# Order and number of semaphore waits, and the place of the branch's condition load, in a four-stage transformer block stack

## What was changed

Where a step has several waits, their order is changed; waits that an earlier step of the same engine has already made are dropped; `value_load` of the condition is made once per front step, ahead of the step's first wait, and the waits of the branch stand inside its arms. Left out below: the same reordering in `values`, in the `tail` steps of TensorE and ScalarE, ahead of the q projection, and in `normalise`.

```diff
@@ -541,18 +541,18 @@
 
             def wide(b):
                 def turn_input():
+                    e.wait_ge(sem["x0_made"], b + 1)
                     if b:
                         e.wait_ge(sem["act_narrow"], 3 * b)
                         e.wait_ge(sem["act_deep"], 9 * b)
-                    e.wait_ge(sem["x0_made"], b + 1)
                     turned(WIDE, x_nat).then_inc(sem["x0_turned"], 1)
 
                 def wide_in(m2):
-                    e.wait_ge(sem[f"dma_raw{m2}"], 16 * (b + 1))
                     if m2 == 0:
                         e.wait_ge(sem["x0_copied"], b + 1)
                     else:
                         e.wait_ge(sem["wide_gelu"], 8 * b + 2 * m2)
+                    e.wait_ge(sem[f"dma_raw{m2}"], 16 * (b + 1))
                     for n in range(2):
                         for k in range(K):
                             cs = slice(k * H + n * P, k * H + (n + 1) * P)
@@ -560,9 +560,9 @@
                     last.then_inc(sem["wide_in"], 1)
 
                 def wide_out(m2):
+                    e.wait_ge(sem["wide_gelu"], 8 * b + 2 * m2 + 2)
                     if m2 == 0 and b:
                         e.wait_ge(sem["dve_sum2"], T * b)
-                    e.wait_ge(sem["wide_gelu"], 8 * b + 2 * m2 + 2)
                     for t in range(T):
                         for n in range(2):
                             cs = slice(K * H + n * H, K * H + (n + 1) * H)
@@ -592,20 +592,20 @@
             def front(b):
                 def branch_in():
                     xa = [(xa_hi[:, k, :], xa_lo[:, k, :]) for k in range(K)]
-                    low = sem["x1_lo"], b + 1
-                    e.wait_ge(sem["x1_hi"], b + 1)
-                    c = e.value_load(idx[0:1, 1, b:b + 1])
+                    high, low = (sem["x1_hi"], b + 1), (sem["x1_lo"], b + 1)
                     with e.If(c == 2):
+                        e.wait_ge(*high)
                         for i in range(2):
                             to_turned(BANK[f"deep{i}"], "w1_sr", SR, 2 * P * i, xa, low).then_inc(sem["pe_deep"], 1)
                     with e.Else():
                         with e.If(c == 1):
+                            e.wait_ge(*high)
                             to_turned(BANK["narrow"], "w1_tsr", H, 0, xa, low).then_inc(sem["pe_narrow"], 1)
                         with e.Else():
+                            e.wait_ge(*high)
                             to_turned(BANK["narrow"], "w1_nr", H, 0, xa, low).then_inc(sem["pe_narrow"], 1)
 
                 def branch_middle():
-                    c = e.value_load(idx[0:1, 1, b:b + 1])
                     with e.If(c == 2):
                         e.wait_ge(sem["dve_deep"], 3 * b + 2)
                         ins = [(hid[:, s, 0, n, :], hid[:, s, 1, n, :]) for s in range(2) for n in range(2)]
@@ -615,23 +615,29 @@
 
                 def branch_out():
                     ins = [(hid[:, 0, 0, n, :], hid[:, 0, 1, n, :]) for n in range(2)]
-                    e.wait_ge(sem["branch_seeded"], b + 1)
-                    c = e.value_load(idx[0:1, 1, b:b + 1])
+
+                    def narrow_ready():
+                        e.wait_ge(sem["dve_narrow"], b + 1)
+                        e.wait_ge(sem["act_narrow"], 3 * b + 3)
+                        e.wait_ge(sem["branch_seeded"], b + 1)
+
                     with e.If(c == 2):
                         e.wait_ge(sem["act_deep"], 9 * b + 9)
+                        e.wait_ge(sem["branch_seeded"], b + 1)
                         to_natural(SUM_F, "w3_sr", 0, ins, (sem["dve_deep"], 3 * b + 3), start=False).then_inc(sem["branch_done"], 1)
                         e.sem_inc(sem["pe_narrow"], 1)
                     with e.Else():
-                        e.wait_ge(sem["act_narrow"], 3 * b + 3)
-                        e.wait_ge(sem["dve_narrow"], b + 1)
                         with e.If(c == 1):
+                            narrow_ready()
                             to_natural(SUM_F, "w2_tsr", 0, ins, start=False).then_inc(sem["branch_done"], 1)
                         with e.Else():
+                            narrow_ready()
                             to_natural(SUM_F, "w2_nr", 0, ins, start=False).then_inc(sem["branch_done"], 1)
 
+                c = e.value_load(idx[0:1, 1, b:b + 1])
+                e.wait_ge(sem["y1_made"], b + 1)
                 if b:
                     e.wait_ge(sem["v_made"], 2 * b)
-                e.wait_ge(sem["y1_made"], b + 1)
                 turned(BANK["y1"], y_nat).then_inc(sem["y1_turned"], 1)
                 yield
                 if not b:
@@ -666,12 +672,14 @@
 
                 def scores(h):
                     g, par, u = h // 2, h % 2, u0 + h
-                    if not u:
-                        e.wait_ge(sem["dve_eye"], 1)
-                    e.wait_ge(sem["mask_made"], b + 1)
-                    e.wait_ge(sem[f"dma_stack{2 * g // NPAIR}"], 48 * (b + 1))
                     if u:
                         e.wait_ge(sem["max_made"], 2 * u)
+                    else:
+                        e.wait_ge(sem["dve_eye"], 1)
+                    if h == 0:
+                        e.wait_ge(sem["mask_made"], b + 1)
+                    if h % 8 == 0:
+                        e.wait_ge(sem[f"dma_stack{h // 8}"], 48 * (b + 1))
                     mm(pS[:, :, :], eye_bf[:, :], mask_add[:, b % 2, :, :], True, False)
                     for t in range(T):
                         last = mm(pS[:, t, :], q_stack[:, g, par, t * P:(t + 1) * P], k_stack[:, g, :], False, True)
@@ -679,22 +687,23 @@
 
                 def turn(h):
                     u = u0 + h
-                    if u:
-                        e.wait_ge(sem["exp_made"], u)
                     for t in range(T):
                         e.wait_ge(sem["subtracted"], T * u + t + 1)
+                        if u and t == 0:
+                            e.wait_ge(sem["exp_made"], u)
                         for k in range(K):
                             last = e.transpose(pX[:, k, t * P:(t + 1) * P], bias_ring[:, u % NBIAS, t, k * P:(k + 1) * P], ident[:, :])
                     last.then_inc(sem["turned"], 1)
 
                 def values(q):
 
+                    e.wait_ge(sem["exp_made"], 4 * q + 4)
                     if q:
                         e.wait_ge(sem["ctx_copied"], q)
                     else:
                         e.wait_ge(sem["dve_zeros"], 1)
-                    e.wait_ge(sem["exp_made"], 4 * q + 4)
-                    e.wait_ge(sem["v_made"], 2 * (q // 4 + 1))
+                    if q % 4 == 0:
+                        e.wait_ge(sem["v_made"], 2 * (q // 4 + 1))
                     for k in range(K):
                         for i in range(4):
                             last = mm(pC[32 * i:32 * i + HD + 1, 0, :], v_aug[:, q // 4 % 2, k, 4 * (q % 4) + i, :],
...
@@ -807,9 +817,9 @@
                         act(gelu_out[:, m2 % 2, n, :], pD[:, WIDE, n, :], ACT.Gelu,
                             bias=chosen[:, b % 2, 2 * m2 + n:2 * m2 + n + 1]).then_inc(sem["wide_gelu"], 1)
 
+                e.wait_ge(sem["x0_turned"], b + 1)
                 if b:
                     e.wait_ge(sem["wide_in"], 4 * b)
-                e.wait_ge(sem["x0_turned"], b + 1)
                 act(flat(x0[:, :, :]), flat(pD[:, WIDE, :, :]), ACT.Copy).then_inc(sem["x0_copied"], 1)
                 yield
                 for m2 in range(NM):
@@ -827,24 +837,31 @@
 
                 def narrow():
                     e.wait_ge(sem["pe_narrow"], b + 1)
+                    hid_free()
                     gelu_and_hi(BANK["narrow"], 0, 0, [chosen[:, b % 2, M + n:M + n + 1] for n in range(2)], "act_narrow", 3 * b)
 
                 def deep(i):
                     name, first = (("L2_cond_b1_sr", 0), ("L2_cond_b1_sr", 2), ("L2_cond_b2_sr", 0))[i]
                     e.wait_ge(sem["pe_deep"], 3 * b + i + 1)
+                    if i == 0:
+                        hid_free()
+                    if i == 2:
+                        e.wait_ge(sem["dve_deep"], 3 * b + 1)
                     gelu_and_hi(BANK[f"deep{i}"], i % 2, i % 2, [col(name, first + n) for n in range(2)], "act_deep", 9 * b + 3 * i)
 
+                c = e.value_load(idx[0:1, 1, b:b + 1])
                 e.wait_ge(sem["y1_turned"], b + 1)
                 if b:
                     e.wait_ge(sem["branch_done"], b)
                 act(flat(xa_hi[:, :, :]), flat(pD[:, BANK["y1"], :, :]), ACT.Copy).then_inc(sem["x1_hi"], 1)
                 yield
-                if b:
-                    e.wait_ge(sem["dma_spill"], 96 * b)
-                e.wait_ge(sem["wide_out"], 4 * b + 4)
-                if not b:
-                    e.wait_ge(sem["dve_cols"], 1)
-                c = e.value_load(idx[0:1, 1, b:b + 1])
+                def hid_free():
+                    if b:
+                        e.wait_ge(sem["dma_spill"], 96 * b)
+                    e.wait_ge(sem["wide_out"], 4 * b + 4)
+                    if not b:
```

(44 more changed lines are left out.)

## What the kernel has to compute

```python
x = rotate_pairs(x, theta, phi)                                  # stage 0
h = gelu(x @ Wi[expert] + bi[expert])                            # stage 1, 256 -> 1024
x = layernorm(x + h @ Wo[expert] + bo[expert]) * gamma[expert] + beta[expert]
if c == 2:   out = gelu(gelu(x @ w1_sr + b1) @ w2_sr + b2) @ w3_sr + b3   # stage 2, c = condition
elif c == 1: out = gelu(x @ w1_tsr + b1_tsr) @ w2_tsr + b2_tsr
else:        out = gelu(x @ w1_nr + b1_nr) @ w2_nr + b2_nr
x = layernorm(x + out) * gamma + beta
y = layernorm(x) * (1 + scale(t)) + shift(t)                     # stage 3
q, k, v = heads(y @ Wq + bq, y @ Wk + bk, y @ Wv + bv)           # 16 heads of 16
p = softmax(where(mask, -inf, q @ k.T / 4 + fside))              # fside: 16 x 256 x 256 per sequence
y = y + (p @ v) @ Wo + bo
h = layernorm(y) * g2 + beta2
x = y + gelu2(h @ W1 + b1) @ W2 + b2                             # 256 -> 1024 -> 256
```

## The kernel as it stood

| | before |
|---|---|
| time, median of 3 runs | 2075.09 us (2072.59 to 2075.19) |
| span of the profiled execution | 2069.5 us |
| TensorE busy | 1921.3 us, 93% |
| VectorE busy | 1590.7 us, 77% |
| ScalarE busy | 1376.7 us, 67% |
| GpSimd busy | 252.4 us, 12% |
| chain that ended last | TensorE 76%, VectorE 12%, issue 5%, ScalarE 4%, DMA 1% |
| mean granted TensorE clock | 0.985 |

### One profiled run, no edit

The page is one execution under the profiler, slowest core; times in us unless marked ns, Lnnn a source line. Parts: engine busy times, 40 slices in busy tenths (PEclk is TensorE's granted clock), DMA queues, the critical chain, the costliest instruction groups (busy, mean ns, idle before and its releaser), DMA issues.

```text
span 2069.5 us, 43614 instructions
## 1 busy us (share of the span) xinstructions
PE 1921.3 (93%) x14354; PEld 1676.1 (81%) x14354; DVE 1590.7 (77%) x5373; ACT 1376.7 (67%) x2210; POOL 252.4 (12%) x361
## 2 busy tenths in 40 slices
PE   5789999999999999999999999999999999999786
PEld 4668888888888888888888888888888888788676
DVE  4577877787887788887777888778888877877774
ACT  3376677677667677767767767766776776666443
POOL 1111111011111011111001111101111110111100
PEclk9799999999999999999999999999999999999998
DMA  6655555665565566654555655556665546653450
GB/s 221 202 172 167 187 153 158 186 203 182 183 178 148 156 202 192 196 181 154 154 187 183 195 172 179 164 174 201 189 196 181 177 146 177 216 159 118 133 153 11
DMA packets 222311, 356.12 MB, mean 172 GB/s; under 512 B 29523, under 2 KB 120147, under 8 KB 222068
## 3 DMA queue, kind: packets, MB, share of 16 engines
q1 hardware_dynamic: 222068, 352.99, 56.0%
HBM read 294.12 MB, written 58.79 MB: 171 GB/s over the span
## 4 chain that ended last, share of the span: by engine, by line
PE 76%; DVE 12%; issue 5%; ACT 4%; DMA 1%; ACTq 0%; SPq 0%; POOL 0%; DVEq 0%; POOLq 0%
PE pD L471 51%; PE pX L687 11%; PE pS L471 9%; DVE bias_ring L1178 4%; PE pC L471 3%; DVE bias_ring L975 3%; PE pC L709 1%; DVE x_nat L972 1%; ACT L777 1%; DVE crossed L972 1%; ACT gelu_out L777 1%; ACT probs L777 1%; ACT hid L777 1%; DVE res L978 0%; DVE y_nat L978 0%
## 5 line engine op out<-in xcount | busy, mean ns | idle before, releaser
L1178 DVE CUSTOM_DVE_ANT_0 bias_ring<-pS,bias_ring 128x256 f32<-128x256 f32 x1024 | 389.5, 418 | 200.3 <-PE pS L471 197.4
L777 ACT ACTIVATE probs<-pX 128x512 f32<-128x512 f32 x512 | 304.6, 595 | 225.1 <-PE pX L687 222.8
L777 ACT ACT_TABLE_LOAD x341 | 437.5, 1283 | 18.9 <-PE pD L471 12.0
L687 PE MATMUL pX<-ident,bias_ring 128*128 128x128 f32 x2048 | 321.2, 280 | 61.4 <-DVE bias_ring L975 49.3
L687 PEld LDWEIGHTS pX<-ident,bias_ring 128*128 128x128 f32 x2048 | 228.9, 141 | 147.2 <-issue 95.9
L975 DVE TENSOR_SCALAR bias_ring<-bias_ring,row_max 128x256 f32<-128x256 f32 x1024 | 321.8, 357 | 18.3
L471 PE MATMUL pS<-k_stack,q_stack 96*128 96x256 f32 x1024 | 304.5, 379 | 0.0
L471 PE MATMUL pD<-x,raw 128*128 128x256 f32 x1024 | 246.4, 384 | 3.0 <-ACT gelu_out L777 1.0
L471 PE MATMUL pD<-raw,gelu_out 128*128 128x256 f32 x1024 | 237.6, 379 | 0.0
L471 PEld LDWEIGHTS pS<-k_stack,q_stack 96*128 96x128 f32 x1024 | 197.9, 193 | 19.8
L471 PEld LDWEIGHTS pD<-x,raw 128*128 128x128 f32 x1024 | 188.2, 191 | 31.8 <-issue 9.7
(11 more groups left out here) (148 smaller groups left out, 3663.4 us busy)
## 6 DMA issues: line engine op xcount, KB each, us to landing
bias_ring<-in_fside SPq DMA_DIRECT2D x512, 256.0 KB, 4.4
raw<-in_experts SPq DMA_DIRECT2D x128, 512.0 KB, 4.7
q_spill<-hid SPq DMA_DIRECT2D x96, 256.0 KB, 3.4
k_spill<-hid SPq DMA_DIRECT2D x96, 256.0 KB, 3.4
q_stack<-q_spill SPq DMA_DIRECT2D x128, 192.0 KB, 4.3
k_stack<-k_spill SPq DMA_DIRECT2D x64, 384.0 KB, 5.6
norm<-in_expert_rows SPq DMA_DIRECT2D x32, 384.0 KB, 4.1
x_nat<-in_x SPq DMA_DIRECT2D x32, 256.0 KB, 3.1
```

Of the source, the lines that this page charges most:

```text
L687: last = e.transpose(pX[:, k, t * P:(t + 1) * P], bias_ring[:, u % NBIAS, t, k * P:(k + 1) * P], ident[:, :])
L777: return e.activation(o, i, func, bias=bias, scale=scale)
L1178: e.tensor_tensor_reduce(bias_ring[:, n, t, :], pS[:, t, :], bias_ring[:, n, t, :], 1.0, -3.4e38, ALU.add, ALU.max, row_max[:, n, t:t + 1] ...
```

## Expected

The prediction took TensorE to bound the kernel, busy 93% of the span. From 2075.1 us it took 9 for the branch and 1.5 for loads on VectorE and ScalarE, added 3 for reordering: about 2068 us, range 2055 to 2080.

## Measured

The kernel now needs 1.2% less time.

| | before | after |
|---|---|---|
| time, median of 5 runs each | 2075.09 us | 2050.3 us (2044.0 to 2053.41) |
| ratio to before, 95% interval | | 0.9877 (0.9861 to 0.9893) |
| span of the profiled execution | 2069.5 us | 2048.5 us |
| TensorE: span less busy time | 148.2 us | 117.9 us |
| mean granted TensorE clock | 0.985 | 0.983 |

The kernel became 24.8 us faster, 1.2%. The interval is 1.07 to 1.39%; the forecast was 7 us.

A forecast was written before the change was run, and what follows sets the result against it.

The forecast's parts named there:

- TensorE bounds the kernel: Whole kernel: TensorE busy 93% of the span, 76% of the chain; the change is worth what leaves its idle time.
- The condition's load leaves the way: TensorE ahead of branch products: 12 us of 18.4 us idle on issue go, some 9 us reach the end.
- what the sum left out: Total for the kernel: 2075.1 - 9 - 1.5 + 3, about 2068 us, its branch term from idle time on issue.
- two of three loads: TensorE's condition loads: two of three go, so about two thirds of 18.4 us idle on issue, 12 us.
- The discount by the share of the chain: TensorE's branch saving: as it carries about three quarters of the chain, some 9 of 12 us reach the end.
- The loads saved on VectorE and ScalarE: Condition loads saved on VectorE (12% of the chain) and ScalarE: perhaps 1 to 2 us more.
- The waits left out in the scores step: TensorE in `scores`: dropped waits give nothing, as no idle time on issue stands before its matmuls.
- Reordering costs about 3 us: TensorE's sleeps, 85 for bias_ring and 27 for probs: second wait passed after the late signal, 0.03 us each.
- The strongest way to the other side: TensorE's 112 sleeps: each extra wait costs 0.14 us, adding 16 us, ending at 2082 us; chance of over 0.2% slower 0.19.

## Looking back

### Why the prediction was wrong

The main cause of the measured gain of 24.8 us is the branch of stage 2, by two things. On TensorE the condition's load and the compare stood between the arrival of xa_hi and the first product (0.44 us of idle weight loads in one sequence read); with the condition loaded once ahead of the step and branched on before the waits, on TensorE alone, the kernel took 2053.8 us, 20.8 us less than before. On ScalarE, in the 10 deep sequences (those with the three-layer branch), a table load of 1283 ns stood behind the wait for TensorE's product, because that wait was written second; with only those two waits swapped the kernel took 2063.9 us, 10.7 us less. The branch part on all engines took 2050.6 us, the whole gain, and all the rest of the change 2074.9 us, none of it. The two single savings sum to 31 us against 24 for both. Their intervals (16 to 23 us and 8 to 15 us), added as independent ones, make an estimated 27 to 36 us, against 19 to 27 us measured for both, so they probably overlap by some us. The traces show the deep sequences losing 1.1 us by the swap, 0.2 us by TensorE's part and 1.2 us by both, which leaves little overlap there; where it lies stays open.

- **"TensorE bounds the kernel, and what the change takes out of its idle time is its worth."** Right for the branch, where idle time fell by 24.4 us and the time by 24.8 us, but not as a rule. With every reordering outside the branch, TensorE's span less busy time fell by 12.8 us and the kernel's time by nothing.
- **"The condition's load leaves the way, about two thirds of the 18.4 us of idle time on issue go, 12 us, and by TensorE's three quarters of the chain 9 us reach the end."** This is the step that failed, in what 12 us of idle time are worth and in what the sum left out. The 12 us themselves came out nearly right: idle time on issue ahead of the branch's products fell from 18.4 to 0.3 us, but 3.1 us of it only changed their name (in the first sequence TensorE waits that long for a bank that ScalarE fills, which counted as issue while the condition's load stood between), and 1.4 us came back at the transposes of y, so 13.6 us went. That two of three loads gave the right share was luck: 12.4 us of it went at one of the three places, ahead of the products from xa_hi. The discount by the share of the chain had no basis: with TensorE's part alone idle time fell by 18.1 us ahead of the branch's products and rose by 2.7 us at the transposes of y, and the time fell by 20.8 us (16 to 23), so no quarter was lost. And the sum counted only idle time labelled issue in two rows that held 30.6 us; the 7.1 us labelled as a wait for ScalarE's hid were part of the same branch and went to 0.9.
- **"The loads saved on VectorE and ScalarE give 1 to 2 us more."** This term was too small and looked at the wrong thing. ScalarE's part was not a load of 0.3 us but the place of a table load of 1.28 us, moved by the order of two waits: 10.7 us by itself. That the wait written second becomes an instruction ahead of the table load was not seen in the diff. The Trainium skill, "ScalarE: Activation LUTs", section "What ACT_TABLE_LOAD costs", gives about 1283 ns for the load, and the trace agrees; it adds a drain of about 1380 ns, and there the measurement decides: the load started some 0.02 us after the exponential's end and the gelu some 0.02 us after the load's.
- **"The waits left out in the scores step give nothing."** Not contradicted: reordering with and without the dropped waits differed by 1.7 us, and the two intervals overlap.
- **"Reordering costs about 3 us, since the second wait is passed after the late signal."** The mechanism was wrong. The wait written first is carried by the guarded instruction; the others pass ahead of it. So the late wait written first shortens a wake: in the median from 116 to 54 ns ahead of the transposes, where it is the subtraction that comes late. It still brought nothing: with that order alone the kernel took 2074.0 us against 2074.7. Two of a head's four transposes wait for a second subtraction 0.26 us later, so about 17 of the 60 ns are left at a head's end. The kernel with all reordering but no branch part took 2074.9 us; with all waits kept as well it took 2076.6 us, 1.9 us slower than before (0.8 to 5 us). If that cost is real its size is near the 3 us forecast, but by luck, as the wakes it was put down to became shorter; where it comes from stays open, as does what became of the idle time that reordering took away at other places than the transposes.
- **The strongest way to the other side** rested on the same reading of the order and did not come: 112 sleeps made longer by 0.14 us each would have cost 16 us. The 85 for the subtraction became shorter by 0.09 us, and those for the exponential, 20 of them after the change, longer by as much.

### What to carry to other kernels

Ask of every wait which instructions stand behind it: a register load, a compare or a table load behind a late wait delays the step each time, and does not if it can pass while the engine would wait or work anyway. Where a step has several waits, look in the instruction stream at which one the guarded instruction carries and which become instructions of their own, above all on an engine that must switch tables. In a row of idle time look at all releasers of the branch that changes, and at the longest single gap: "issue" may hide a wait that a register load has carried. Do not scale a saving on the busiest engine by its share of the chain; but a shorter wake is worth little if the same step waits again.

### What the runs showed of the hardware

- The profile's idle time can fall without a gain. In the head read, the transposes started 0.09 us sooner after the subtraction and were then counted busy 0.07 us longer.
- A wake of TensorE for a wait that is a separate instruction took longer than for one that the weight load carries. From the signal to the first transpose it was 135 ns in the median for the subtraction written second (85 gaps) and 44 ns for the exponential written first (27 gaps), in the same kernel; with the order turned round in the kernel after it was 44 ns for the subtraction (85 gaps) and 135 ns for the exponential (20 gaps).
- On ScalarE a table load passed ahead of the wait that the gelu carried, and behind the one that was a separate instruction: it started 0.02 us after the exponential's end in the one kernel and 1.30 us after it in the other.
- The condition's load from SBUF took 302 ns on TensorE in the median behind the wait, and the compare with its branch 68 to 361 ns. Moved to the start of the front step the load took 560 ns (after, at its line):

```profile
L637 PEldq TENSOR_LOAD <-idx x32: 304/560/902, 31.9 to 1897.4; - x32
```

and yet TensorE's idle time there rose by only 2.1 us in all, 1.4 us of it on issue.
